# In-projections, sums over tokens and the absolute FFN weight sums at other steps of a state-space layer's kernel

### Which function is being tuned?

```python
xz = einsum('bld,ed->ble', hidden_states, in_proj_w)           # the in-projection
x, z = xz[..., :d_inner], xz[..., d_inner:]
x = silu(causal_conv4(x) + conv_b)
dt, Bm, Cm = split(x @ x_proj_w.T)
dt = softplus(dt @ dt_proj_w.T + dt_proj_b)
h = exp(dt * A) * h + dt * Bm * x                              # step by step over the tokens
y = (sum_n h * Cm + x * D) * silu(z)
x1 = layernorm(hidden_states + y @ out_proj_w.T)

def quantize(W):                                               # W1 and W2 of the FFN
    gamma = mean(abs(W))
    return clip(round(W / (gamma + 1e-5)), -1, 1)
out = layernorm(x1 + relu(x1 @ Wq1.T + b1) @ Wq2.T + b2)
```

### Which lines change?

Three placements change in the 192 steps. Of each chunk's eight in-projections (chunks 3 to 8), the first goes to the step 2 before the next chunk boundary (step 22 of 24), and the others follow from step 4 to 16 instead of 6 to 18. The transposes of dt x come two steps earlier where their input is there. The sums over tokens whose second group is at place 15 or 17 of a chunk, and those of the last chunk, come one step later. The eight abs_sums leave the last own chunk: each piece is loaded a second time, into a buffer of its own (it lies over bb), and summed in steps 10, 26, 45, 64, 82, 98, 118 and 140. The loads into raw stay; the comparison in the FFN now waits for them.

```diff
-SUM_AT = {3 * u + 2: n for u, n in ((11, 6), (13, 0), (15, 1), (27, 2), (29, 3), (31, 4), (33, 5), (41, 7))}
-LAG = 3
-XZ_AT = {2: 6, **{m: 4 for m in range(3, OWN + 1)}}
+XZ_AT = {2: tuple(range(6, 22, 2)), **{m: (-2,) + tuple(range(4, 18, 2)) for m in range(3, OWN + 1)}}
...
-XZ_STEP = {when(m, 2, XZ_AT[m] + 2 * i): (m, i) for m in range(2, OWN) for i in range(NB) if (m, i) != (2, 0)}
-OWN_X_STEP = {when(OWN, 2, XZ_AT[OWN] + 2 * i): i for i in range(NB)}
+XZ_STEP = {when(m, 2, XZ_AT[m][i]): (m, i) for m in range(2, OWN) for i in range(NB) if (m, i) != (2, 0)}
+OWN_X_STEP = {when(OWN, 2, XZ_AT[OWN][i]): i for i in range(NB)}
...
+DTXT_STEP = {4 * n if n < 2 or n % 6 == 1 else 4 * n - 2: n for n in range(GROUPS // 4)}
+
+def sum_step(j):
+
+    last = 2 * j + 1
+    step = last + (3 if last % SLOTS_PER in (15, 17) or last >= (PRE_CHUNKS - 1) * SLOTS_PER + 1 else 2)
+    return min(step, GROUPS)
+
+SUM_T_STEP = {}
+for _j in range(GROUPS // 2):
+    SUM_T_STEP.setdefault(sum_step(_j), []).append(_j)
+ABS_LOAD_AT = {18 + 6 * n: n for n in range(2 * KM)}
+ABS_STEP = {s: n for n, s in enumerate((10, 26, 45, 64, 82, 98, 118, 140))}
-CORR_STEP = when(OWN, 2, 2)
+CORR_STEP = when(OWN, 2, -8)
...
-        sums = over("sums", [P, 2 * KM], "wxp", next(small))
+        sums = sb("sums", [P, 2 * KM])
+        piece = over("piece", [P, DFF], "bb", 0)
...
+                if b in ABS_LOAD_AT:
+                    n = ABS_LOAD_AT[b]
+                    if n:
+                        sp.wait_ge(sums_ready, n)
+                    load_piece(piece, n, piece_in)
...
             sp.wait_ge(b_out, 16)
+            sp.wait_ge(sums_ready, 2 * KM)
             for u in range(BB_RING):
                 load_bb(first, u)
...
-            def abs_sum(c, n):
-
-                wait_full(dve, "dt", c, NB - 1)
-                dve.wait_ge(raw_in[n], 16)
-                nc.vector.tensor_reduce(sums[:, n:n + 1], raw[n][:, :], AX.X, ALU.add, apply_absolute_value=True)\
+            def abs_sum(n):
+
+                dve.wait_ge(piece_in, 16 * (n + 1))
+                nc.vector.tensor_reduce(sums[:, n:n + 1], piece[:, :], AX.X, ALU.add, apply_absolute_value=True)\
                     .then_inc(sums_ready, 1)
...
             for s in range(GROUPS):
                 pre_weigh(s)
+                if s in ABS_STEP:
+                    abs_sum(ABS_STEP[s])
...
-                    if is_last and at in SUM_AT:
-                        abs_sum(c, SUM_AT[at])
...
             for s in range(GROUPS):
-                if s % 4 == 0:
-                    transpose_dtx(s // 4)
+                if s in DTXT_STEP:
+                    transpose_dtx(DTXT_STEP[s])
                 make_arg(s)
...
-                if s % 2 and s >= LAG:
-                    sum_over_t((s - LAG) // 2)
-            for j in range((GROUPS - LAG) // 2 + (GROUPS - LAG) % 2, GROUPS // 2):
+                for j in SUM_T_STEP.get(s, ()):
+                    sum_over_t(j)
+            for j in SUM_T_STEP[GROUPS]:
                 sum_over_t(j)
```

More of the change, by code:

```diff
@@ L529, in layer @@
         bias_in = sem("bias_in")
+        piece_in = sem("piece_in")
         sums_ready = sem("sums_ready")
@@ L653, in load_x, with load_piece @@
                     .then_inc(x_in, 16)
+            def load_piece(to, n, signal):
+                if n < KM:
+                    sp.dma_start(to[:, :], w1[n * P:(n + 1) * P, :]).then_inc(signal, 16)
+                else:
+                    part = w2[(n - KM) * KM * P:(n - KM + 1) * KM * P, :]
+                    sp.dma_start(to[:, :].rearrange("p (j e) -> p j e", j=KM), part.rearrange("(j p) e -> p j e", p=P))\
+                        .then_inc(signal, 16)
             def load_weights(c, n):
@@ L668, in load_weights @@
                     wait(sp, scanned, c, SCANS, SCANS // 2)
[L669 to L674, removed]
+                load_piece(raw[n], n, raw_in[n])
             def load_biases(c):
@@ L1510, in compare_below @@
                     dve.wait_ge(quantised, n)
+                dve.wait_ge(raw_in[n], 16)
                 nc.vector.tensor_scalar(below[:, :], raw[n][:, :], thr[:, n // KM, 1:2], None, ALU.is_lt)\
```

### What does the profiler show before the change?

One profiled execution on the slowest core, in us unless ns is written; L12 is line 12 of the kernel. 1 busy time (PEld: TensorE's weight loads), 2 busy tenths in 40 slices (PEclk: granted clock), 3 DMA queues, 4 the chain that ended last, 5 costly groups with the idle time before them and its releaser, 6 DMA issues.

```text
span 1536.6 us, 22891 instructions; the slowest of 8 cores (1529.9 to 1536.6 us)
## 1 busy us (share of the span) xinstructions
PE 1348.1 (88%) x8516; PEld 734.2 (48%) x8516; DVE 1235.9 (80%) x1181; ACT 1034.3 (67%) x1664; POOL 740.1 (48%) x646
## 2 busy tenths in 40 slices
PE   7869999899898998989988856999878877869997
PEld 3324344343343443434333335676565665555875
DVE  5577979879798797897986679998889999866544
ACT  3557868678687786786776548889887787840221
POOL 3752636346254371550220049887798788640000
PEclk9959999899898998989999978999989899989999
DMA  5300101111011010110101026355245533310101
GB/s 139 94 0 21 49 15 36 29 29 49 8 36 35 22 35 8 29 49 15 29 1 29 1 56 156 97 111 104 75 129 152 156 120 114 103 65 1 55 12 43
DMA packets 48173, 88.60 MB, mean 58 GB/s; under 512 B 6240, under 2 KB 10464, under 8 KB 47552
## 3 DMA queue, kind: packets, MB, share of 16 engines
q1 hardware_dynamic: 48064, 87.15, 20.9%
HBM read 82.87 MB, written 4.26 MB: 57 GB/s over the span
## 4 chain that ended last, share of the span: by engine, by line
PE 64%; DVE 11%; ACT 9%; issue 7%; POOL 6%; DMA 3%; DVEq 0%; SPq 0%; POOLq 0%; ACTq 0%
PE psum L1992 12%; PE psum L1978 12%; PE psum L1910 10%; DVE h L1432 6%; POOL dbu L980 4%; PE psum L2121 4%; PE psum L2134 4%; PE psum L1785 4%; PE psum L1954 3%; PE psum L1935 3%; PE psum L1838 3%; PE psum L1844 2%; PE psum L1965 2%; PE psum L1924 2%; ACT pre_p L1209 2%
## 5 line engine op out<-in xcount | busy, mean ns | idle before, releaser
L1569 DVE TENSOR_TENSOR pre_p<-pre_p,psum 128x2048 f32<-128x2048 f32 x192 | 437.7, 2280 | 131.6 <-ACT pre_p L1209 130.5
L1209 ACT ACTIVATE pre_p<-psum 128x1024 f32<-128x1024 f32 x384 | 372.2, 1022 | 162.0 <-PE psum L1978 160.8
L1432 DVE TENSOR_TENSOR_SCAN h<-psum,carry,dbu 128x512 f32<-128x512 f32 x256 | 314.9, 1269 | 37.5 <-ACT psum L1034 17.1
L980 POOL TENSOR_TENSOR dbu<-dtx,bb 128x1024 f32<-128x1024 f32 x128 | 305.0, 2383 | 66.5 <-DVE dtx L1627 60.0
L1978 PE MATMUL psum<-diag_a,pre_r 32*128 32x512 f32 x1536 | 254.1, 670 | 54.9 <-ACT pre_p L1209 54.9
L1838 PE MATMUL psum<-ident,h 128*128 128x128 f32 x1024 | 167.9, 296 | 80.2 <-ACT ch L1047 53.5
L1034 ACT ACTIVATE psum<-dt,aneg 128x512 f32<-128x512 f32 x256 | 180.5, 707 | 70.5 <-DVE h L1432 64.0
L1992 PE MATMUL psum<-pre_p,pre_z 128*32 128x256 f32 x3072 | 201.5, 407 | 1.7 <-DVE pre_p L1569 1.7
L1910 PE MATMUL psum<-pre_xt,win 128*128 128x387 f32 x512 | 187.2, 509 | 9.0 <-DMA pre_xt<-x_pre 4.9
L1838 PEld LDWEIGHTS psum<-ident,h 128*128 128x128 f32 x1024 | 125.5, 152 | 139.9 <-ACT ch L1047 49.2
L1047 ACT ACTIVATE ch<-psum,ct 128x256 f32<-128x256 f32 x416 | 176.0, 486 | 21.6 <-PE psum L1838 21.2
(11 more groups left out here) (133 smaller groups left out, 1765.5 us busy)
## 6 DMA issues: line engine op xcount, KB each, us to landing
bb<-b_rows SPq DMA_DIRECT2D x128, 256.0 KB, 4.1
win<-w_in SPq DMA_DIRECT2D x96, 256.0 KB, 2.7
raw<-w SPq DMA_DIRECT2D x8, 1024.0 KB, 7.7
pre_xt<-x_pre SPq DMA_DIRECT2D x7, 774.0 KB, 6.6
wout<-w_out SPq DMA_DIRECT2D x8, 256.0 KB, 5.7
xres<-x_tm SPq DMA_DIRECT2D x2, 1024.0 KB, 7.6
x<-xres SPq DMA_DIRECT2D x2, 1024.0 KB, 5.8
xr<-x SPq DMA_DIRECT2D x2, 1024.0 KB, 5.5
```

Of the source, the lines that this page charges most:

```text
L980: nc.gpsimd.tensor_tensor(dbu[:, u % 2, :, :], dtx[:, pair(q), :], bb[:, u % BB_RING:u % BB_RING + 1, :].to_broadcast([P, 2, TC]), ALU.mul ...
L1209: nc.scalar.activation(to, ARG_HALF[half], ACT.Exp).then_inc(exp_done, 1)
L1432: nc.vector.tensor_tensor_scan(h[:, H_SLOT[u], j, :], DA[j][:, :], dbu[:, u % 2, j, :], carry[:, c.par, n, i:i + 1], ALU.mult, ALU.add).th ...
L1569: nc.vector.tensor_tensor(weights, weights, dtx_t.unsqueeze(2).broadcast_to([P, 4, NS, ROWS]), ALU.mult)\
```

### How long did it take before?

| | |
|---|---|
| time, median of 3 runs | 1538.32 us (lowest 1537.77) |
| profiled execution, its own time | 1538.54 us |
| span of the slowest core in it | 1536.6 us (8 cores: 1529.9 to 1536.6) |
| busy: PE, DVE, ACT, POOL | 1348.1, 1235.9, 1034.3, 740.1 us |
| chain that ended last | PE 64%, DVE 11%, ACT 9%, issue 7%, POOL 6%, DMA 3% |
| mean granted TensorE clock | 0.935 on the slowest core |

### What was predicted before the run?

TensorE was taken to set the pace for most of a chunk (93.2 of 100 us busy), except at the chunk-end pause, with VectorE the next limit. Terms: 24 - 6 + 12 = 30 us won, giving 1508 us, range 1486 to 1530.

### Did it help?

The kernel now needs 2.3% less time.

The changed kernel takes 1502.18 us (median of 4 runs, 1501.04 to 1503.28). Its ratio to the kernel before is 0.9766, with a 95% interval of 0.9747 to 0.9786: 2.3% faster, about 36 us. All ratios compare undisturbed runs of the two kernels on the same chip.

The account below looks back on a forecast made before the run.

Parts of the forecast that it names:

- The absolute sums leave the last own chunk: Last own chunk: VectorE loses 18.1 us of absolute sums, of which 12 us count as won because its scans also wait for GpSimd.
- The absolute sums delay the steps: In the 192 steps: absolute sums moved there delay a weighing on VectorE, costing about 6 us.
- the way to the other side: Steps: every reduction delays by its full length and moved sums stall TensorE; 25 us lost, about 1550 us; slower by over 2%: 0.05.
- The chunk ends: Six chunk ends: an in-projection and a transpose fill TensorE's 4.9 us pause at ScalarE's table change; 4 us each, 24 us.
- The clock: Behind the pause at each chunk end: make_arg and a sum run slow, about 3.5 us; a pause under 2 us costs less.

### Why was the prediction right in its total and wrong in its places?

The forecast was 1508 us, from 24 us won at six chunk ends, 6 us lost to absolute sums in the steps and 12 us won in the last own chunk; 1502.18 us were measured, inside the range of 1486 to 1530. The direction held, and so did two of the three terms. That the total came so close is in part luck: a term that was too large stood against one that was missing. Below, "steps" is the time from the first make_arg to the last sum over tokens, "own chunks" that from the first scan to the last, both as medians of the eight cores.

- The absolute sums leave the last own chunk: 12 us forecast. With the whole change the own chunks took 446.6 us instead of 457.8, so 11.2; with the absolute sums moved alone, 13.0. The argument was right as well: VectorE got 18 us back, and its wait for GpSimd's product, in 120 us of that chunk, rose from 1.0 to 7.0 us, with GpSimd busy for 108.9 us instead of 96.9.
- The absolute sums delay the steps: 6 us forecast. With all placements but without the absolute sums the steps took 781.0 us, with them 785.8, so 4.8. The 25 us of loss in the steps, which the prediction named as the way to the other side, did not come.
- The chunk ends: 24 us forecast, 4 at each of six; this is the step that failed by its size. With the in-projections moved alone the steps became 9.8 us shorter. The second to sixth chunk won 14.5 of 498.1 us, 2.9 each; the third, fourth and fifth won 3.8 each on most cores, so the size at a good end was right. At the end of the first chunk, which is the sixth of the forecast's ends, the in-projection ran ahead of the table change, and TensorE's wait grew from 2.0 to 4.6 us instead of being filled. The step that lost its in-projection became a light one in which TensorE waits for the exponential, and behind the filled ends the last two chunks lost 3.8 us. The sums at places 15 and 17, which the forecast did not price, put work into that light step and are worth another 4.7: with these put back in the whole change the steps took 790.5 us.
- The clock: the forecast counted 3.5 us for it at each end, and said that a pause of under 2 us should cost less clock. Its measure was too short: it set the slow make_arg of 2.90 us against one of 1.14, but a make_arg that starts behind a wait for the exponential takes 1.95 us where the granted clock is 1.00, so the two slow pieces cost 2.7 us. Four useless matmuls put into that pause, with nothing taken from another step, cut it from 4.9 to 2.1 us, and on six cores of eight make_arg behind it still took 2.90 us (core 2) and the steps were as before (811.4 to 814.0 us). On the other two the slow stretch fell ahead of the pause, and the second to sixth chunk were 3.2 us shorter each, the shorter wait included. So how the in-projections' gain divides between the work taken out of the crowded steps and the clock is not shown. Both moved: with the in-projections alone the granted clock between 290 and 690 us was 0.96 to 0.99 on the eight cores, before 0.94 to 0.96, and with the whole change 0.98 to 0.99.
- The last chunk of steps: not in the sum at all, and the largest part of the gain that one placement gave alone. With only its sums over tokens moved one step later, the steps fell from 812.5 to 800.5 us, at a ratio of 0.9927. There the dt projection and the sum had stood in one step and little in the next, and TensorE stood still for 1.26 us in most pairs of steps, until the exponential was done: behind 705 us it waited for it 19.8 us before and 10.8 with this edit, with 6.0 for a table change in both.

So the main cause of the measured 36 us is the better spread of TensorE's work over the steps, which became 26.7 us shorter. It gave 12.0 us in the last chunk of steps by the sums (alone), 9.8 us by the in-projections (alone), 4.7 us by the sums at places 15 and 17 (put back), and about 5 us that were not isolated; less 4.8 us for the absolute sums. The 9.8 and the 4.7 are read from one profiled execution each; the ratios of those two kernels, with intervals of 0.9913 to 1.0032 to the kernel before and of 0.9693 to 0.9844, are too wide to show them. The other cause is the last own chunk, which lost eight reductions from an engine that was busy 115.4 of 120 us: 11.2 us. An average busy share of TensorE, 93 of 100 us in the middle of the steps, hid what mattered: which step had too much and which too little.

What came in return is a new limit. Between 290 and 690 us TensorE waited 29.7 us for ScalarE's exponential before the change and 0.7 after it (core 2), but now 11.3 us for VectorE's weighing; VectorE is busy 91 of 100 us, and is the next limit of the steps.

### What carries over to other kernels?

Where two engines hand one buffer back and forth in every step, look at the work of each step, not at the busy share of the stage: in a step with only the handed-over work in it, the first engine waits for the other one (here 1.26 us in most pairs of steps of the last chunk), and the cure is to move work there from the step beside it. Work that nobody needs, put into the pause at the chunk ends, won nothing on six cores of eight. Price every place where a schedule changes, the dull ones at the end of a stage too. Work moved from a stage that an engine limits to a stage where the same engine has spare time wins until the next engine in the first stage is as tight.

### What did the runs show of the hardware?

The same instructions can find TensorE's clock in two states. Windows of the kernel before, core 2 (window, its length, busy us and instructions of PE, PEld, DVE, ACT and POOL, then the granted clock, DMA share and GB/s):

```profile
474.00:482.00 8.00, 6.74 (x68) 2.61 (x60) 7.93 (x7) 6.94 (x10) 3.76 (x4) 1.00 0.28 92
482.00:487.00 5.00, 0.15 (x4) 0.00 (x0) 5.00 (x6) 4.97 (x5) 0.86 (x1) 0.71 0.00 0
487.00:494.00 7.00, 6.92 (x43) 2.95 (x44) 5.91 (x5) 3.20 (x4) 2.18 (x3) 0.50 0.00 0
494.00:500.00 6.00, 6.00 (x40) 2.36 (x42) 2.72 (x3) 2.45 (x3) 0.00 (x0) 0.98 0.02 3
```

The clock falls in the pause and stays at half, 1.2 of 2.4 GHz, for the 7 us behind it, though TensorE is busy for 6.92 of them. The Trainium skill, page "TensorE: Matmul & The Clock Gate", Part 1, describes this gate as a throttle that activity releases. The trace agrees: 0.50 in the 7 us behind the pause and 0.98 in the 6 us after these.

The Trainium skill, in Part 1 of the same page, "TensorE: Matmul & The Clock Gate", says that the number of matmuls that run at the lower clock varies from run to run of one kernel. The runs agree: with four useless matmuls put into the pause, two cores of eight got through the steps 12 us faster than the rest, with the slow stretch ahead of the pause at the end of the fourth chunk. In other runs of that kernel it was core 7 alone (a span of 1520.3 us, the others 1531.6 to 1539.4), core 0 alone (1518.2), or none.

A long pause was not needed for the fall. On one of those two cores the granted clock was 0.59 from 469 to 473 us; in the 6 us before, it was 0.99, TensorE was busy for 4.74 us, and its longest wait was 1.26 us.

The pause itself is two table loads around a silu, 1.28 us each in the trace. The Trainium skill, page "ScalarE: Activation LUTs", section "What ACT_TABLE_LOAD costs", gives the load as about 1283 ns. The trace agrees (1283 ns mean). No run here takes the loads away.
